# Tail of an encoder with a feed-forward network on eight cores: the second tile's last steps by segments of 256 tokens

## The chip, the cores and the metric

One Trainium2 chip. The program runs on 8 cores at once, each with one batch of the input. The metric is the device time in microseconds (us) of the slowest core, and of several runs their median.

## The reference

The input x has 8 batches of 1024 tokens of 128 features. First a four-layer encoder with linear attention gives x1 = x + layernorm(encoder(layernorm(x))). Then the feed-forward network, which is all that the change touches:

```python
def _tlin(x, w, s):                      # w holds only -1, 0 and 1
    return einsum('bsi,oi->bso', x, w) * s
h = silu(_tlin(n, w1_w, w1_s)) * _tlin(n, w2_w, w2_s)     # n = layernorm(x1); 128 -> 512
h = gelu(_tlin(h, h1_w, h1_s), approximate=False)         # 512 -> 512
h = gelu(_tlin(h, h2_w, h2_s), approximate=False)         # 512 -> 512
y = _tlin(h, w3_w, w3_s)                                  # 512 -> 128
out = x1 + layernorm(y)
```

## The kernel before

A core holds its batch of 1024 tokens in SBUF. Work is cut in two tiles of 512 tokens (`TILES`, NT = 512), four segments of 256 (`SEGS`, SEG = 256, SPT = 2 to a tile) and eight chunks of 128 (`CH`). The 512 inner units of the network are four blocks of 128 (KB = 4). In the network features lie on the partitions and tokens on the columns, so an output block of a tile fills one PSUM bank (128 x 512 fp32).

Numbers are split into a high part and a remainder, so that matmuls in the short format give fp32 results: a tile `ahi`/`ghi` and a tile `alo`/`glo`. `exact` (line 909 and 912, with line 911 for general weights) multiplies a weight block with both. TensorE chooses by a flag between two bodies of instructions: the one for weights that the short format holds exactly (two matmuls for each product; this one runs here), and a general one with three. Both are made by `pe_network`.

Each engine runs its instructions in the order in which the program issues them for it, and semaphores tie the engines together. The order of the tail is written out by hand in `pe_network` and in the blocks of the other engines. It is, in the kernel before, for the second hidden product and what follows (h2, then y):

- **TensorE**: h2 of tile 1, blocks 0 and 1; the output sum y of tile 0 (`pe_down(0)`); h2 of tile 1, block 2; the token products of segments 0 and 1 (`pe_out_tokens`, line 1036: y transposed and centred, by chunks, in fp32); h2 of tile 1, block 3; `pe_down(1)`, which waits for the remainder of each block of inner units (`g2lo_done`); the token products of segments 2 and 3.
- **ScalarE**: for each block the exact Gelu twice from the same bank, once to fp32 (`g32`, line 998) and once to the rounded high part (line 999); after the blocks 0 and 1 of tile 1 the copies of y of the segments 0 and 1 out of PSUM (`act_y`, line 1025); then the blocks 2 and 3; then the table load for ln and exp (line 1287); then the copies of y of segments 2 and 3, and for them the inverse standard deviation as exp(-0.5 ln(var + eps)) (`act_ry`, lines 770 and 772).
- **VectorE**: the remainder `g32 - ahi` of each block (line 1012); between blocks 2 and 3 of tile 1 the mean and variance of each token of tile 0 (`dve_y_stats(0)`, lines 838 and 843); after block 3 the results of segments 0 and 1 (`dve_out`, line 1052: y * rsqrt + x1); then the statistics of segments 2 and 3 together and their results.
- **GpSimd**: the inverse standard deviation of tile 0 in two small steps (`pool_ry(0)`, lines 778 and 780), once both segments' variances are there.
- **SP** (the queue of the transfers): one store of 128 KB for each segment (line 1128) when its result is ready (`ob_done`).

The banks of tile t are 4t to 4t + 3; y of a tile lies in bank 4t, the token products in the two banks behind it.

Of the kernel before, what the change touches and what calls it, by code (L numbers as in the profile page):

```python
# [10 lines left out]
ALU = mybir.AluOpType  # L11
ACT = mybir.ActivationFunctionType
# [3 lines left out]
CORES, T, D, H, L, HID = 8, 1024, 128, 16, 4, 512  # L16
P = 128
NT = 512
TILES = T // NT
SEG = 256  # L20
SEGS = T // SEG
SPT = NT // SEG
# [3 lines left out]
KB = HID // P  # L26
# [10 lines left out]
OG, OU, OH1, OH2, OD = 0, HID, 2 * HID, 2 * HID + KB * HID, 2 * HID + 2 * KB * HID  # L37
# [4 lines left out]
VS1, VB1, VS2, VB2, VBO, VB2F, VSF, VBF, VG, VU, VH1, VH2 = 0, 4, 8, 12, 16, 20, 24, 25, 26, 30, 34, 38  # L42
# [27 lines left out]
def encoder_ffn(nc, x, consts, embed, wpack, vecs, brow, fpack, out):  # L70
    with ExitStack() as ctx:
        def sb(name, shape, dt=F32, to=ctx):
            return to.enter_context(nc.sbuf_tensor(name, shape, dt))
# [9 lines left out]
        vec = sb("vec", [P, VCOLS])  # L83
# [6 lines left out]
        st, mv, rs = sb("st", [P, CH, 6]), sb("mv", [P, CH, 2]), sb("rs", [P, CH])  # L90
# [3 lines left out]
        ahi, alo = sb("ahi", [P, KB, T], F32R), sb("alo", [P, KB, T], F32R)  # L94
# [21 lines left out]
        ghi, glo = sb("ghi", [P, KB, T], F32R), sb("glo", [P, KB, T], F32R)  # L116
        g32 = sb("g32", [P, 4, NT])
        sg = sb("sg", [P, 4, NT])
        u, xn = sb("u", [P, T]), sb("xn", [P, T])
        yf, ob = sb("yf", [P, T]), sb("ob", [P, T])  # L120
# [4 lines left out]
        def bank(k):  # L125
            return banks[k][:, :]


        def sems(names):
            return [sem(n) for n in names.split()]  # L130
# [30 lines left out]
        h1_mm, g1_done, g1lo_done, h2_mm, g2_done, g2lo_done = sems("h1_mm g1_done g1lo_done h2_mm g2_done g2lo_done")  # L161
        y_mm, yf_done, yt_mm, yst_done, yag_done, vy_done, lny_done, ry_done, ob_done, stored = sems(
            "y_mm yf_done yt_mm yst_done yag_done vy_done lny_done ry_done ob_done stored")

        def tile(t):
            return slice(t * NT, (t + 1) * NT)

        def seg(s):
            return slice(s * SEG, (s + 1) * SEG)

        def part(s):

            return slice(s % SPT * SEG, (s % SPT + 1) * SEG)

        def seg_chunks(s):
            return range(s * SC, (s + 1) * SC)
# [370 lines left out]
        def pe_warm_up(n, k=WARM):  # L547

            for _ in range(n):
                nc.tensor.matmul(bank(k)[:, 0:P], ones[:, :], ones[:, :], start=True, stop=True)  # L550
# [196 lines left out]
        def sc(a, s):  # L747
            return a[:, s * SC:(s + 1) * SC]
# [83 lines left out]
        def dve_token_stats(segs, src, stats, mean_var, source_done, stats_done, aggr_done, first=0):  # L832

            dve = nc.vector
            for s in segs:
                dve.wait_ge(source_done, s + 1)
                for c in seg_chunks(s):
                    last = dve.bn_stats(stats[:, c, :], src(c))
                last.then_inc(stats_done, 1)
            for s in segs:  # L840
                dve.wait_ge(stats_done, s - first + 1)
                for c in seg_chunks(s):
                    last = dve.bn_aggr(mean_var[:, c, :], stats[:, c, :])
                last.then_inc(aggr_done, 1)
# [62 lines left out]
        def exact(pe, out_ap, lo, w, xh, xl, start, stop):  # L907

            pe.matmul(out_ap, fhi[:, w], xh, start=start, stop=False)  # L909
            if lo is not None:  # L910
                pe.matmul(out_ap, lo[:, w], xh, start=False, stop=False)
            return pe.matmul(out_ap, fhi[:, w], xl, start=False, stop=stop)  # L912
# [49 lines left out]
        def pe_hidden(t, lo, w0, hi, low, lo_done, done, ks, blocks):  # L962

            pe = nc.tensor
            for k in ks:
                pe.wait_ge(*lo_done(k))
                for m in blocks:
                    w = slice(w0 + k * HID + m * P, w0 + k * HID + (m + 1) * P)
                    last = exact(pe, bank(4 * t + m), lo, w, hi[:, k, tile(t)], low[:, k, tile(t)], k == 0, k == KB - 1)
                    if k == KB - 1:  # L970
                        last.then_inc(done, 1)
# [6 lines left out]
        def pe_hidden2(t, lo, blocks):  # L978

            for m in blocks:  # L980
                pe_hidden(t, lo, OH2, ghi, glo, lambda k: (g1lo_done, KB * t + k + 1), h2_mm, range(KB), range(m, m + 1))
# [7 lines left out]
        def act_hidden(t, vs, mm, hi, done, slot_free, blocks=range(KB)):  # L989

            act = nc.scalar
            for m in blocks:
                n = KB * t + m
                act.wait_ge(mm, n + 1)

                act.wait_ge(*slot_free(n))
                scale = vec[:, vs + m:vs + m + 1]
                act.activation(g32[:, n % 4, :], bank(4 * t + m), ACT.Gelu, scale=scale)  # L998
                act.activation(hi[:, m, tile(t)], bank(4 * t + m), ACT.Gelu, scale=scale).then_inc(done, 1)

        def act_hidden1(t):
            act_hidden(t, VH1, h1_mm, ghi, g1_done, lambda n: (grlo_done[n], 2) if n < KB else (g1lo_done, n - KB + 1))

        def act_hidden2(t, blocks):
            act_hidden(t, VH2, h2_mm, ahi, g2_done, lambda n: (g1lo_done, KB + n + 1) if n < KB else (g2lo_done, n - KB + 1), blocks)

        def dve_hidden_lo(t, hi, low, ready, done, blocks=range(KB)):
            dve = nc.vector
            for m in blocks:
                n = KB * t + m  # L1010
                dve.wait_ge(ready, n + 1)
                dve.tensor_tensor(low[:, m, tile(t)], g32[:, n % 4, :], hi[:, m, tile(t)], ALU.subtract).then_inc(done, 1)

        def pe_down(t, lo):
            pe = nc.tensor
            for k in range(KB):
                pe.wait_ge(g2lo_done, KB * t + k + 1)
                w = slice(OD + k * D, OD + (k + 1) * D)
                last = exact(pe, bank(4 * t), lo, w, ahi[:, k, tile(t)], alo[:, k, tile(t)], k == 0, k == KB - 1)
            last.then_inc(y_mm, 1)  # L1020

        def act_y(s):
            act = nc.scalar
            act.wait_ge(y_mm, s // SPT + 1)
            act.activation(yf[:, seg(s)], bank(4 * (s // SPT))[:, part(s)], ACT.Copy).then_inc(yf_done, 1)

        def yt(c):

# [7 lines left out]
                last = pe.matmul(yt(c), yf[:, xcols(c)], gdown[:, :], start=True, stop=True)  # L1036
            last.then_inc(yt_mm, 1)

        def dve_y_stats(t):
            dve_token_stats(range(t * SPT, (t + 1) * SPT), yt, st, mv, yt_mm, yst_done, yag_done)  # L1040

        def pool_ry(t):
            pool_rsqrt(ry, mv, slice(t * TC, (t + 1) * TC), yag_done, SPT * (t + 1), vy_done, t + 1, ry_done, SPT)
# [1 line left out]
        def act_ry(s):  # L1045
            act_rsqrt(ry, sc(mv, s)[:, :, 1], 1.0, yag_done, lny_done, ry_done, s, SPT)
# [8 lines left out]
        def pe_network(lo):  # L1055
            pe_xnt(0)
            pe_warm_up(KEEP_WARM // 4)
            pe_xnt(1)
            pe_final(3)
            pe_gated(0, lo, range(KB))  # L1060
            pe_hidden1(0, lo, range(KB - 1))
            pe_xnt(2)
            pe_xnt(3)
            pe_hidden1(0, lo, range(KB - 1, KB), range(2))
            pe_gated(1, lo, range(2))

            pe_hidden1(0, lo, range(KB - 1, KB), range(2, KB))
            pe_gated(1, lo, range(2, KB))
            pe_hidden1(1, lo, range(2), range(2))
            pe_hidden1(1, lo, range(2), range(2, KB))  # L1070
            pe_hidden1(1, lo, range(2, KB))
            pe_hidden2_first(lo)
            pe_hidden2(1, lo, range(2))
            pe_down(0, lo)
            pe_hidden2(1, lo, range(2, 3))
            pe_out_tokens(0)
            pe_out_tokens(1)
            pe_hidden2(1, lo, range(3, KB))
            pe_down(1, lo)
            pe_out_tokens(2)  # L1080
            pe_out_tokens(3)

        with nc.Block() as block:
# [92 lines left out]
            def _(act):  # L1176
# [9 lines left out]
                for l in range(L):  # L1186
# [38 lines left out]
                    n = 2 * l + 1  # L1225
# [56 lines left out]
                act_hidden2(0, range(KB))  # L1282
                act_hidden2(1, range(2))
                act_y(0)
                act_y(1)
                act_hidden2(1, range(2, KB))
                act.preload_act_table_set("natural_log_exp_and_others")
                act_y(2)
                act_y(3)
                act_ry(2)  # L1290
                act_ry(3)

            @block.vector
            def _(dve):
# [131 lines left out]
                for t in range(TILES):  # L1426
                    dve_hidden_lo(t, ghi, glo, g1_done, g1lo_done)
                dve_hidden_lo(0, ahi, alo, g2_done, g2lo_done)
                dve_hidden_lo(1, ahi, alo, g2_done, g2lo_done, range(KB - 1))
                dve_y_stats(0)  # L1430
                dve_hidden_lo(1, ahi, alo, g2_done, g2lo_done, range(KB - 1, KB))
                dve_out(0)
                dve_out(1)
                dve_y_stats(1)
                dve_out(2)
                dve_out(3)

# [140 lines left out]
```

## Time and profile before

| | |
|---|---|
| median of 3 runs | 187.75 us (187.74 to 187.82) |
| profiled execution, its own time | 186.56 us |
| its span, slowest core | 184.8 us (all cores 183.1 to 184.8) |
| TensorE matmuls busy | 171.2 us, 93% of the span |
| TensorE weight loads busy | 143.4 us, 78% |
| VectorE busy | 140.6 us, 76% |
| ScalarE busy | 128.3 us, 69% |
| GpSimd busy | 74.5 us, 40% |

Busy shares are means over the whole span. The span is the time from the first to the last instruction of a core; the execution's own time has in addition what lies around it. The chain of waits is followed back from the last instruction: each piece is what the one behind it had to wait for. In the timeline a row is one instruction, or several of the same kind in a row (x4), and the time in brackets is how long the engine had been idle before it.

### The profile page before, as it was taken

What the parts mean: (1) busy time and instruction counts of PE and PEld (TensorE: products, weight loads), DVE (VectorE), ACT (ScalarE), POOL (GpSimd) and SP (SyncE); (2) the same over time, 40 slices, a digit from 0 to 9 for tenths busy, and PEclk for the clock granted to TensorE, in tenths of its full rate; (3) what the DMA queues carried; (4) which work ended last, traced back from release to release, by engine and by line L of the source; (5) the groups of instructions that cost most, each with busy time, mean ns of one, the idle gap of its engine ahead of it and who ended that gap; (6) DMA issues with size and microseconds to landing.
All of it is one profiled execution on the core that took longest, in us unless ns stands there. A gap on an engine that the chain in (4) does not pass through costs nothing.

```text
span 184.8 us, 3107 instructions; the slowest of 8 cores (183.1 to 184.8 us)
## 1 busy us (share of the span) xinstructions
PE 171.2 (93%) x970; PEld 143.4 (78%) x970; DVE 140.6 (76%) x357; ACT 128.3 (69%) x324; POOL 74.5 (40%) x100
## 2 busy tenths in 40 slices
PE   7789999999999999999999999997989889999970
PEld 7668878879978778978889868997857668888840
DVE  6875976996886998987889876986688483555354
ACT  2456676867976856976887876859580489998461
POOL 2373347374567373486456537101566020000020
PEclk9999999999999999999999999999699999999999
DMA  3899714000023000000000000000000000000011
GB/s 104 225 310 329 260 26 151 4 0 0 2 49 125 2 0 0 5 0 0 0 0 4 2 0 0 4 0 5 0 0 0 0 0 4 0 2 0 0 56 58
DMA packets 2904, 7.97 MB, mean 43 GB/s; under 512 B 452, under 2 KB 1220, under 8 KB 2760
## 3 DMA queue, kind: packets, MB, share of 16 engines
q1 hardware_dynamic: 2744, 7.75, 13.8%
q8 instruction: 8, 0.13, 0.3%
q14 instruction: 8, 0.07, 0.1%
q10 hardware_dynamic: 144, 0.02, 0.1%
HBM read 7.25 MB, written 0.52 MB: 42 GB/s over the span
## 4 chain that ended last, share of the span: by engine, by line
PE 68%; DVE 16%; ACT 9%; DMA 3%; issue 2%; POOL 0%; DVEq 0%; ACTq 0%
PE bank L909 9%; PE bank L592 9%; PE bank L912 8%; DVE alo L392 5%; PE bank L648 4%; PE bank L676 4%; PE bank L580 3%; PE bank L657 3%; PE bank L698 3%; PE bank L699 3%; DMA vec<-vecs 3%; PE bank L621 2%; PE bank L623 2%; PE bank L622 2%; PE bank L615 2%
## 5 line engine op out<-in xcount | busy, mean ns | idle before, releaser
L340 POOL TENSOR_TENSOR hlo<-hf,hhi 127x256 fp32r<-127x256 f32 x28 | 20.5, 740 | 14.5 <-DVE hf L333 13.7
L528 POOL TENSOR_TENSOR wlo<-wall,whi 128x512 fp32r<-128x512 f32 (+1 forms) x12 | 14.3, 1191 | 18.1 <-ACT whi L438 18.1
L459 ACT ACTIVATE bank<-bank 128x256 f32<-128x256 f32 x32 | 11.7, 365 | 12.2 <-PE bank L592 11.9
L323 DVE TENSOR_TENSOR hhi<-xc,bank 127x256 fp32r<-127x256 f32 x32 | 13.4, 418 | 8.6 <-ACT bank L464 8.3
L592 PE MATMUL bank<-sq,ones 128*128 128x256 f32 x64 | 19.0, 399 | 1.0 <-ACT sq L453 0.8
L392 DVE SCALAR_TENSOR_TENSOR alo<-bank,ahi 128x512 fp32r<-128x512 f32 x32 | 19.6, 677 | 0.0
L501 ACT ACTIVATE ahi<-bank 128x512 fp32r<-128x512 f32 x32 | 16.5, 603 | 3.6 <-PE bank L707 3.6
L909 PE MATMUL bank<-ahi,fhi 128*128 128x512 f32 x40 | 16.0, 401 | 2.4 <-POOL alo L960 0.9
L621 PE MATMUL bank<-ahi,whi 128*128 128x256 f32 (+1 forms) x52 | 16.9, 326 | 0.4 <-DVE alo L392 0.4
L698 PE MATMUL bank<-hhi,whi 128*128 128x256 f32 x64 | 17.2, 305 | 0.1
L453 ACT ACTIVATE sq<-xc 128x256 f32<-128x256 f32 x27 | 10.9, 413 | 9.0 <-DVE xc L398 5.4
L622 PE MATMUL bank<-ahi,wlo 128*128 128x256 f32 (+1 forms) x52 | 15.9, 305 | 0.0
L623 PE MATMUL bank<-alo,whi 128*128 128x256 f32 (+1 forms) x52 | 15.9, 305 | 0.0
L699 PE MATMUL bank<-hhi,wlo 128*128 128x256 f32 x64 | 15.7, 281 | 0.0
L912 PE MATMUL bank<-alo,fhi 128*128 128x512 f32 x40 | 15.6, 391 | 0.0
L515 POOL TENSOR_TENSOR sq<-xc 128x256 f32<-128x256 f32 x9 | 5.5, 612 | 20.9 <-DVE xc L398 9.0
L544 POOL TENSOR_TENSOR flo<-fw,fhi 128x512 fp32r<-128x512 f32 x11 | 13.8, 1277 | 0.0
L998 ACT ACTIVATE g<-bank,vec 128x512 f32<-128x512 f32 x16 | 11.5, 718 | 3.3 <-PE bank L912 3.2
L592 PEld LDWEIGHTS bank<-sq,ones 128*128 128x128 f32 x64 | 10.2, 189 | 4.6 <-ACT sq L453 3.2
L698 PEld LDWEIGHTS bank<-hhi,whi 128*128 128x128 f32 x64 | 12.1, 189 | 1.5 <-DVE hf L333 0.8
L909 PE MATMUL bank<-ghi,fhi 128*128 128x512 f32 x32 | 12.6, 395 | 0.0
L912 PE MATMUL bank<-glo,fhi 128*128 128x512 f32 x32 | 12.6, 392 | 0.0
(164 smaller groups left out, 496.7 us busy)
## 6 DMA issues: line engine op xcount, KB each, us to landing
fw<-fpack SPq DMA_DIRECT2D x1, 2816.0 KB, 16.0
wall<-wpack SPq DMA_DIRECT2D x3, 448.0 KB, 4.4
wall<-wpack SPq DMA_DIRECT2D x4, 320.0 KB, 6.9
xt<-x SPq DMA_DIRECT2D x2, 256.0 KB, 4.7
emb<-embed SPq DMA_DIRECT2D x2, 256.0 KB, 5.4
out<-ob SPq DMA_DIRECT2D x4, 128.0 KB, 1.8
wall<-wpack SPq DMA_DIRECT2D x1, 256.0 KB, 8.5
wall<-wpack SPq DMA_DIRECT2D x1, 192.0 KB, 4.5
```

The source lines that it names most:

```text
L340: engine.tensor_tensor(feats(hlo)[:, seg(s)], product, feats(hhi)[:, seg(s)], ALU.subtract).then_inc(lo_done[s], 1)
L392: dve.scalar_tensor_tensor(alo[:, m, tile(t)], bank(4 * t + m), 0.0, ahi[:, m, tile(t)], ALU.max, ALU.subtract).then_inc(rlo_done, 1)
L501: act.activation(ahi[:, m, tile(t)], bank(4 * t + m), ACT.Relu).then_inc(rhi_done, 1)
L528: pool.tensor_tensor(wlo[:, l % 2, cols], wall[:, l % 2, cols], whi[:, l % 2, cols], ALU.subtract).then_inc(done, 1)
L592: pe.matmul(rstd(j, s), ones[:, :], sq[:, seg(s)], start=True, stop=True).then_inc(var_done, 1)
L621: pe.matmul(out_ap, lhi, rhi, start=start, stop=False)
L622: pe.matmul(out_ap, llo, rhi, start=False, stop=False)
L623: return pe.matmul(out_ap, lhi, rlo, start=False, stop=stop)
L698: pe.matmul(o, whi[:, l % 2, w1_cols(m)], hhi[:, seg(s)], start=s % SPT == 0, stop=False)
L699: pe.matmul(o, wlo[:, l % 2, w1_cols(m)], hhi[:, seg(s)], start=False, stop=False)
L909: pe.matmul(out_ap, fhi[:, w], xh, start=start, stop=False)
L912: return pe.matmul(out_ap, fhi[:, w], xl, start=False, stop=stop)
```

## The change

The last block (3) of inner units of tile 1 and all that follows it for this tile is done by segments of 256 tokens, each with its own instructions, banks (`TAIL` for the block's sums, `YLAST` for y) and semaphore counts:

- TensorE sums block 3 for segment 2 and then for segment 3, then y for segment 2 and for segment 3, each matmul on 256 columns.
- ScalarE does the two Gelus of block 3 by segment, then copies y of segments 2 and 3; the table load for ln and exp comes after these copies.
- VectorE does the remainder of block 3 by segment, and the statistics of segment 2 and of segment 3 one after the other, no longer both statistics first and both aggregates then. The statistics of tile 0 are put ahead of the remainder of block 2.
- GpSimd and SP keep their instructions.

```diff
--- before.py
+++ after.py
@@ -998,6 +998,42 @@
                 act.activation(g32[:, n % 4, :], bank(4 * t + m), ACT.Gelu, scale=scale)
                 act.activation(hi[:, m, tile(t)], bank(4 * t + m), ACT.Gelu, scale=scale).then_inc(done, 1)
 
+        TAIL = {2: 7, 3: 3}
+        YLAST = {2: 4, 3: 0}
+
+        def pe_hidden2_tail(s, lo):
+
+            pe = nc.tensor
+            if s == SEGS - 1:
+                pe.wait_ge(g2_done, KB)
+            for k in range(KB):
+                w = slice(OH2 + k * HID + (KB - 1) * P, OH2 + k * HID + KB * P)
+                last = exact(pe, bank(TAIL[s])[:, 0:SEG], lo, w, ghi[:, k, seg(s)], glo[:, k, seg(s)], k == 0, k == KB - 1)
+            last.then_inc(h2_mm, 1)
+
+        def act_hidden2_tail(s):
+            act = nc.scalar
+            act.wait_ge(h2_mm, 2 * KB + s - SPT)
+            act.wait_ge(g2lo_done, KB)
+            scale = vec[:, VH2 + KB - 1:VH2 + KB]
+            act.activation(g32[:, KB - 1, part(s)], bank(TAIL[s])[:, 0:SEG], ACT.Gelu, scale=scale)
+            act.activation(ahi[:, KB - 1, seg(s)], bank(TAIL[s])[:, 0:SEG], ACT.Gelu, scale=scale).then_inc(g2_done, 1)
+
+        def dve_hidden2_tail(s):
+            dve = nc.vector
+            dve.wait_ge(g2_done, 2 * KB + s - SPT)
+            dve.tensor_tensor(alo[:, KB - 1, seg(s)], g32[:, KB - 1, part(s)], ahi[:, KB - 1, seg(s)], ALU.subtract).then_inc(g2lo_done, 1)
+
+        def pe_down_tail(s, lo):
+            pe = nc.tensor
+            o = bank(YLAST[s])[:, 0:SEG]
+            for k in range(KB):
+                w = slice(OD + k * D, OD + (k + 1) * D)
+                n = KB + k + 1 + (s - SPT if k == KB - 1 else 0)
+                pe.wait_ge(g2lo_done, n)
+                last = exact(pe, o, lo, w, ahi[:, k, seg(s)], alo[:, k, seg(s)], k == 0, k == KB - 1)
+            last.then_inc(y_mm, 1)
+
         def act_hidden1(t):
             act_hidden(t, VH1, h1_mm, ghi, g1_done, lambda n: (grlo_done[n], 2) if n < KB else (g1lo_done, n - KB + 1))
 
@@ -1021,8 +1057,9 @@
 
         def act_y(s):
             act = nc.scalar
-            act.wait_ge(y_mm, s // SPT + 1)
-            act.activation(yf[:, seg(s)], bank(4 * (s // SPT))[:, part(s)], ACT.Copy).then_inc(yf_done, 1)
+            act.wait_ge(y_mm, 1 if s < SPT else s)
+            y = bank(0)[:, part(s)] if s < SPT else bank(YLAST[s])[:, 0:SEG]
+            act.activation(yf[:, seg(s)], y, ACT.Copy).then_inc(yf_done, 1)
 
         def yt(c):
 
@@ -1036,8 +1073,8 @@
                 last = pe.matmul(yt(c), yf[:, xcols(c)], gdown[:, :], start=True, stop=True)
             last.then_inc(yt_mm, 1)
 
-        def dve_y_stats(t):
-            dve_token_stats(range(t * SPT, (t + 1) * SPT), yt, st, mv, yt_mm, yst_done, yag_done)
+        def dve_y_stats(*segs):
+            dve_token_stats(segs, yt, st, mv, yt_mm, yst_done, yag_done)
 
         def pool_ry(t):
             pool_rsqrt(ry, mv, slice(t * TC, (t + 1) * TC), yag_done, SPT * (t + 1), vy_done, t + 1, ry_done, SPT)
@@ -1075,8 +1112,10 @@
             pe_hidden2(1, lo, range(2, 3))
             pe_out_tokens(0)
             pe_out_tokens(1)
-            pe_hidden2(1, lo, range(3, KB))
-            pe_down(1, lo)
+            pe_hidden2_tail(2, lo)
+            pe_hidden2_tail(3, lo)
+            pe_down_tail(2, lo)
+            pe_down_tail(3, lo)
             pe_out_tokens(2)
             pe_out_tokens(3)
 
@@ -1283,10 +1322,12 @@
                 act_hidden2(1, range(2))
                 act_y(0)
                 act_y(1)
-                act_hidden2(1, range(2, KB))
-                act.preload_act_table_set("natural_log_exp_and_others")
+                act_hidden2(1, range(2, 3))
+                act_hidden2_tail(2)
+                act_hidden2_tail(3)
                 act_y(2)
                 act_y(3)
+                act.preload_act_table_set("natural_log_exp_and_others")
                 act_ry(2)
                 act_ry(3)
 
@@ -1426,12 +1467,15 @@
                 for t in range(TILES):
                     dve_hidden_lo(t, ghi, glo, g1_done, g1lo_done)
                 dve_hidden_lo(0, ahi, alo, g2_done, g2lo_done)
-                dve_hidden_lo(1, ahi, alo, g2_done, g2lo_done, range(KB - 1))
-                dve_y_stats(0)
-                dve_hidden_lo(1, ahi, alo, g2_done, g2lo_done, range(KB - 1, KB))
+                dve_hidden_lo(1, ahi, alo, g2_done, g2lo_done, range(2))
+                dve_y_stats(0, 1)
+                dve_hidden_lo(1, ahi, alo, g2_done, g2lo_done, range(2, 3))
+                dve_hidden2_tail(2)
+                dve_hidden2_tail(3)
                 dve_out(0)
                 dve_out(1)
-                dve_y_stats(1)
+                dve_y_stats(2)
+                dve_y_stats(3)
                 dve_out(2)
                 dve_out(3)
 
```

## Rows read from the trace of the kernel before

**Rows 1.** Cores: span from first to last instruction, mean granted clock.

```profile
core 7: 184.8 us, clock 0.991
```

**Rows 2.** Chain of waits, 172 to 186 us: start us, us, what.

```profile
173.06 0.89 PE bank L1036 x8
173.96 0.23 PE bank L909
...
175.56 0.24 PE bank L912
...
175.83 0.69 ACT g L998
176.51 0.59 ACT ahi L999
...
177.13 0.70 DVE alo L1012
...
177.87 0.51 PE bank L909
...
178.65 0.39 ACT yf L1025
...
179.08 0.73 PE bank L1036 x4
...
179.83 0.94 DVE st L838 x4
...
180.96 0.21 ACT ry L770
...
181.43 0.61 DVE ob L1052 x2
```

**Rows 3.** Timeline, 170.5 to 186 us: start us, us, engine, line, op.

```profile
174.40 0.69 DVE L1012 TENSOR_TENSOR alo<-g,ahi 128x512 fp32r<-128x512 f32 x1 [3.02 <-ACT ahi L999]
...
176.41 0.68 ACT L999 ACTIVATE ahi<-bank,vec 128x512 fp32r<-128x512 f32 x1
...
176.60 1.01 POOL L780 TENSOR_TENSOR ry<-ry,half_neg 128x4 f32<-128x4 f32 x1
...
177.11 1.28 ACT L1287 ACT_TABLE_LOAD   x1
...
177.74 1.12 DVE L1052 SCALAR_TENSOR_TENSOR ob<-bank,ry,xt 128x128 f32<-128x128 f32 x4
...
181.43 1.13 DVE L1052 SCALAR_TENSOR_TENSOR ob<-bank,ry,xt 128x128 f32<-128x128 f32 x4 [0.37 <-ACT ry L772]
```

**Rows 4.** Timeline of TensorE, 117 to 127.5 us.

```profile
123.81 0.28 PE L622 MATMUL bank<-ahi,wlo 128*128 128x256 f32 x1
...
126.32 0.28 PE L623 MATMUL bank<-alo,whi 128*128 128x256 f32 x1
```

**Rows 5.** Groups of weight loads, shapes apart: count, busy us, mean ns, idle us.

```profile
L622 PEld LDWEIGHTS bank<-ahi,wlo 128*128 128x128 f32 x52 | 9.8, 188 | 0.7
```

**Rows 6.** Groups of ScalarE, shapes apart: count, busy us, mean ns, idle us.

```profile
L501 ACT ACTIVATE ahi<-bank 128x512 fp32r<-128x512 f32 x32 | 16.5, 603 | 3.6 <-PE bank L707 3.6
...
L1025 ACT ACTIVATE yf<-bank 128x256 f32<-128x256 f32 x4 | 1.3, 381 | 0.8 <-PE bank L912 0.8
```

**Rows 7.** Groups of VectorE, shapes apart.

```profile
L1012 DVE TENSOR_TENSOR alo<-g,ahi 128x512 fp32r<-128x512 f32 x8 | 5.5, 692 | 7.6 <-ACT ahi L999 7.6
...
L904 DVE TENSOR_TENSOR hlo<-bank,hhi 128x256 fp32r<-128x256 f32 x4 | 1.7, 422 | 1.2 <-ACT hhi L899 1.2
```

**Rows 8.** Timeline of VectorE, 136 to 153 us: one segment's statistics and aggregates.

```profile
139.89 0.47 DVE L838 BATCH_NORM_STATS2 st<-xt 128x6 f32<-128x128 f32 x2
140.40 0.25 DVE L843 BATCH_NORM_AGGREGATE mv<-st 128x2 f32<-128x6 f32 x2
```

**Rows 9.** Timeline of ScalarE, 150.5 to 153.6 us.

```profile
152.19 1.28 ACT L1279 ACT_TABLE_LOAD   x1
153.49 0.69 ACT L998 ACTIVATE g<-bank,vec 128x512 f32<-128x512 f32 x1
```

## The prediction

> **What bounds the kernel now.** I read the spans of the cores first: the slowest core of the profiled execution needs 184.8 us [rows 1], its whole time is 186.56 us, and the median of the runs is 187.75 us. I take a difference in the span as the same difference in the median. The change touches only the last dozen us, so everything before about 173 us is taken as it stands.
>
> Next comes the chain of waits over the end [rows 2]. From the token products at 173.06 it runs on TensorE through the second tile's last unit block, and then it goes round all engines, one after the other: two Gelus, VectorE's subtraction, the last two matmuls of the output sum, the copy of y, the token products, the statistics, ln and exp, the result. Nothing on it waits for a DMA before the store. From 175.80, where the block is summed, until the logarithm at 180.96 it takes 5.16 us, and TensorE works only part of this: it has six matmuls of the output sum to put beside the Gelus, then it stands still until 177.87. After y is summed at about 178.63, another 2.33 us pass until that logarithm.
>
> The timeline of all engines over the same stretch shows what lies beside the chain [rows 3]: the table load of ScalarE (1.28 us from 177.11) runs while the chain is on VectorE and TensorE, and the first tile's four results (1.12 us from 177.74) too. Both are free today.
>
> **TensorE's part.** Removed: sixteen matmuls of 512 columns (eight for unit block 3, eight for the output sum; the exact network needs two for each product). Added: thirty-two of 256 columns. The 512 ones succeed each other by 0.23 us [rows 2], eight of them filling 173.96 to 175.80. The nearest row for the new ones is the last encoder layer's second product, also weights against 256 token columns with a new weight block for each matmul: from the second to the twenty-fourth, 22 steps take 126.32 - 123.81 = 2.51 us, 0.114 us each [rows 4]. Splitting therefore costs nothing in columns. From 173.96, by groups of eight (0.91 us): segment 2's block is summed at 174.87, segment 3's at 175.78, y(2) at 176.69, y(3) at 177.61, if nothing stalls.
>
> A rule speaks against this: the Trainium skill, "TensorE: Matmul & The Clock Gate", section "Part 3: Packing small matmuls", says that weight loads overlap with matmuls in flight only when the row groups differ, and here every load takes all rows. By that rule the new matmuls would be spaced by a load and a matmul, and the change would lose. The trace disagrees: such a load takes 188 ns [rows 5], and the matmuls to which these loads belong are spaced by 114 ns.
>
> **Do the pieces arrive in time?** A Gelu of 256 columns isn't in the trace. ScalarE's PSUM read takes 603 ns at 512 columns (L501) and 381 ns at 256 (the copies of y), so half the columns save 222 ns [rows 6]; a Gelu of 512 takes 0.69 us and the next starts about 0.58 later [rows 2]. I take 0.47 us, 0.36 us from start to start; the bounds are half of 0.69 and the whole of it. VectorE's subtraction takes 692 ns at 512 and 422 ns at 256 [rows 7], and the next instruction starts 0.08 us before its end. Handovers are 0.02 to VectorE and ScalarE, 0.04 to TensorE [rows 2].
> - Segment 2: Gelus from 174.89, the second ends at 175.72, the subtraction at 176.16. Its user, the seventh matmul of y(2), comes at 175.78 + 6 x 0.114 = 176.46. Slack 0.26 after the handover.
> - Segment 3: Gelus from 175.80, end 176.63, subtraction until 177.07. Its user comes at 176.69 + 0.68 = 177.37. Slack 0.26 again.
>
> So the cover that is lacking now (six matmuls, 1.4 us) becomes a whole segment's eight plus six, and the stall goes. y(3) is there at 177.61 in place of 178.63: 1.02 us.
>
> **Moved on VectorE.** The first tile's statistics are put ahead of the subtraction of unit block 2. They wait for the token products, the first half at about 173.06 + 0.45; the subtraction is queued behind them. Four statistics take 0.94 [rows 2] and the four aggregates some 0.36, bounded by two of them, which end 0.76 after their segment's start [rows 8]; so they are done at about 174.75 and the subtraction starts there, not at 174.40 [rows 3], ending 175.45. Its user, the fifth matmul of y(2), comes at 176.24. Free, with 0.75 us to spare. GpSimd's rsqrt for the first tile starts with the aggregates, about 1.4 us earlier; its last step (1.01 us from 176.60 today [rows 3]) then ends at about 176.2, so the first tile's results start behind segment 3's subtraction at 177.0 and end at 178.1. Their stores leave SP's queue earlier, far from the last ones.
>
> **The table load.** It is moved from behind the last Gelu to behind the last copy of y, and so from beside the chain onto it: the logarithm is queued behind it. Copy of segment 2: 176.71 to 177.09, free. Copy of segment 3: 177.63 to 178.02 (0.39 [rows 2]). Load: 178.04 to 179.32. Logarithm of segment 2: 179.34.
>
> What has it to beat? The token products of segment 2 are queued behind y(3), and end at 177.61 + 0.45 = 178.06 (half of the 0.89 [rows 2]); VectorE is busy with the first tile's results until about 178.1, then a segment's statistics take 0.76 [rows 8]: ready at 178.86, 0.46 before the load's end. Segment 3: copy done 178.02, products 0.73 after a handover [rows 2], 178.79; statistics 178.81 to 179.57; its logarithm would issue at about 179.68. So the table load becomes the last wait. It costs about 0.46 us against a load that is hidden.
>
> A rule gives it a higher price: the Trainium skill, "ScalarE: Activation LUTs", section "What ACT_TABLE_LOAD costs", counts some 1.38 us of draining besides the 1.28 us load. By it the whole gain would be about 0.2 us. The earlier switch to Gelu disagrees: the load ends at 153.47, and the next Gelu starts at 153.49 [rows 9]; before the load at 177.11 the last Gelu ended at 177.09 [rows 3].
>
> **Sum.** The logarithm comes at 179.34 in place of 180.96: 1.62 us (1.02 of TensorE's stall and restart; 0.60 since 2.33 us of copy, products and statistics become 1.73 us of copy and load). The rest (exp, the results of two segments, the last store) is the same instructions at the same distance; the four result instructions of the last two segments take 1.13 [rows 3] as before and the store's landing isn't touched. 184.8 - 1.6 = 183.2 us of span; 187.75 - 1.62 = **186.1 us**.
>
> **Rivals.**
> - **Small instructions are dear.** If Gelu and subtraction of 256 columns take as long as of 512, segment 3's Gelus run from 176.05, the second ends at 177.32, the subtraction at 178.03, and two matmuls restarted after a stop take 0.75 [rows 2] less two times 0.114: y(3) at 178.59, 0.98 later. 1.62 - 0.98 = 0.64 gained: 187.1 us. Against: rows 6 and 7.
> - **VectorE becomes the bound.** If the first tile's results start no earlier than today's 177.74 (GpSimd late), they end at 178.86, segment 2's statistics at 179.56, segment 3's at 180.23, its exp at 180.68, its result at 181.31 in place of 180.93: 186.5 us. For: the slack of segment 3's statistics is only 0.11. Against: GpSimd waits for nothing but the aggregates.
> - **The load costs double on its path.** Everything as forecast, but with the table switch costing 2 x 1.28 when something is queued right behind it: 1.62 - 1.28 = 0.34 gained, 187.4 us, not to be told from no change. The page on ScalarE is near to it. Against: rows 9.
> - **Slower: weight loads set TensorE's pace.** If in this run of thirty-two the 188 ns of a weight load [rows 5] are the step, y(3) comes at 173.96 + 32 x 0.188 = 179.98, 2.37 late, and as the table load starts only behind its copy, all of it shows: 188.5 us. It decides from a step of 0.114 + 1.62 / 32 = 0.165 us. For: each weight block is loaded twice as often as today. Against: rows 4, the same loads at 0.114. The page on TensorE is near to it.
>
> **How the numbers follow.** Forecast 0.68; VectorE 0.09; dear instructions 0.08; double load 0.06; weight loads 0.09. About 0.2% (0.38 us) is what a measurement of this kernel can tell from no change. Faster: 0.68 + 0.09 + 0.08 = 0.85; same 0.06; slower 0.09. The range reaches from 185.8 (all slacks hold and handovers save 0.3 more) to the dear instructions' 187.1, and holds the first three, 0.85.
>
> **What would show it.** TensorE without a gap from the first segment's block to y(3), with steps near 0.114, would confirm the first term; idle before the seventh matmul of either output sum names the dear instructions. In the chain of waits the table load should stand between the copy of y and the logarithm, which should wait for nothing else; a logarithm waiting for VectorE's aggregates means that VectorE is the bound. Steps of 0.165 or more, or a gap around the table load, make the prediction wrong.

## The result, and the profile after

The changed kernel takes 185.62 us (median of 6 runs, against 187.59 us for the kernel before, also of 6): ratio 0.9892, 95% interval 0.9856 to 0.9927, so it is faster by 2.0 us, by the interval 187.59 x 0.0073 = 1.4 to 187.59 x 0.0144 = 2.7. One of the six runs of the changed kernel took 195.1 us with one half of the chip's cores at a lower clock; the ratio leaves it out, and so do the comparisons below with such runs. The forecast was 186.1 us within 185.8 to 187.1: the direction holds, the size is near, and the measured time lies 0.2 us below the range.

The profiled execution took 185.5 us. Its cores, with span and mean granted clock (an excerpt of the view that answers to rows 1):

```profile
core 3: 183.5 us, clock 0.984
...
core 6: 183.8 us, clock 0.984
core 7: 181.8 us, clock 0.994
```

The slowest core is 6, with a span of 183.8 us, 1.0 us less than the slowest one of before [rows 1]. But six of the eight cores need only about 182. Keep this in mind; the end of this section comes back to it. The chain of waits at the end of core 6 (start us, us, what), to be read against rows 2:

```profile
173.48 0.89 PE bank L1073 x8
174.37 0.12 PE bank L909
...
178.06 0.13 PE bank L912
...
178.22 0.38 ACT yf L1062
...
178.62 1.28 ACT L1330
...
179.91 0.21 ACT ry L770
...
180.38 0.61 DVE ob L1089 x2
```

Between the end of the token products of tile 0 (173.48 + 0.89 = 174.37) and the copy of y(3) there is nothing but TensorE: thirty-two matmuls one after the other until 178.19. The standstill before the last two matmuls [rows 2, the gap to 177.87] is gone. Then come copy, table load, logarithm, exp and results. The timeline of the same core shows what the other engines do meanwhile:

```profile
175.10 0.66 DVE L1048 TENSOR_TENSOR alo<-g,ahi 128x512 fp32r<-128x512 f32 x1
...
175.73 0.47 ACT L1020 ACTIVATE ahi<-bank,vec 128x256 fp32r<-128x256 f32 x1
...
175.96 1.01 POOL L780 TENSOR_TENSOR ry<-ry,half_neg 128x4 f32<-128x4 f32 x1
...
176.23 0.43 DVE L1025 TENSOR_TENSOR alo<-g,ahi 128x256 fp32r<-128x256 f32 x1 [0.47 <-ACT ahi L1020]
...
176.67 0.46 ACT L1020 ACTIVATE ahi<-bank,vec 128x256 fp32r<-128x256 f32 x1
...
177.17 0.42 DVE L1025 TENSOR_TENSOR alo<-g,ahi 128x256 fp32r<-128x256 f32 x1 [0.51 <-ACT ahi L1020]
...
177.51 1.12 DVE L1089 SCALAR_TENSOR_TENSOR ob<-bank,ry,xt 128x128 f32<-128x128 f32 x4
...
177.78 0.28 PE L909 MATMUL bank<-ahi,fhi 128*128 128x256 f32 x1
...
178.66 0.49 DVE L838 BATCH_NORM_STATS2 st<-bank 128x6 f32<-128x128 f32 x2
179.19 0.25 DVE L843 BATCH_NORM_AGGREGATE mv<-st 128x2 f32<-128x6 f32 x2
...
179.93 0.25 DVE L843 BATCH_NORM_AGGREGATE mv<-st 128x2 f32<-128x6 f32 x2
...
180.26 0.19 ACT L770 ACTIVATE ry<-mv 128x2 f32<-128x2 f32 x1
```

Both halves of the block pass through ScalarE and VectorE while TensorE works: the remainder of segment 3 is done at 177.17 + 0.42 = 177.59, and its user, the seventh matmul of y(3), starts at 177.78. The statistics of segment 2 are complete at 179.19 + 0.25 = 179.44, while the logarithm starts at 179.91, right behind the load.

A measure that holds for every core: D, the time from the end of the token products of tile 0 to the logarithm of segment 2.

| | before | forecast | after |
|---|---|---|---|
| token products of tile 0 end, to y(3) summed | 4.67 | 3.65 | 3.82 |
| y(3) summed, to logarithm | 2.33 | 1.73 | 1.72 |
| D | 7.00 | 5.38 | 5.54 |

D is 6.99 to 7.01 us on all eight cores before and 5.53 to 5.55 on all eight after, and the last result ends 8.6 and 7.14 us behind the token products. So the tail is shorter by **1.46 us**, and whichever two cores are compared, by 1.44 to 1.48.

That isn't 1.97 us, the difference of the medians. The rest isn't in the tail: the slowest core of before had its token products done at 173.95 us, that of after at 174.37, while the other cores of both are between 172.3 and 174.1. When a core gets there is a matter of the 172 us ahead, which the change doesn't touch, and the time of an execution is that of the slowest of eight. Three of the experiments are about this.

### The profile page after: what moved, and what is told of

Its sections match the earlier page's. It is cut to its first block, busy times and chain, and to the rows that moved or that the text cites. A ratio compares the mean times of both kernels' runs of the same rounds, so it can differ in the third digit from the quotient of the medians.

```text
span 183.8 us, 3143 instructions; the slowest of 8 cores (181.8 to 183.8 us)
## 1 busy us (share of the span) xinstructions
PE 172.3 (94%) x986; PEld 146.0 (79%) x986; DVE 141.1 (77%) x358; ACT 129.0 (70%) x326; POOL 74.7 (41%) x100
## 4 chain that ended last, share of the span: by engine, by line
PE 71%; DVE 15%; ACT 9%; issue 2%; POOL 1%; DVEq 0%; ACTq 0%; POOLq 0%
PE bank L909 9%; PE bank L592 9%; PE bank L912 8%; DVE alo L392 5%; PE bank L648 4%; PE bank L676 4%; PE bank L580 4%; PE bank L550 4%; PE bank L657 3%; PE bank L698 3%; PE bank L699 3%; PE bank L621 2%; PE bank L623 2%; PE bank L622 2%; PE bank L615 2%
## 5 line engine op out<-in xcount | busy, mean ns | idle before, releaser
L459 ACT ACTIVATE bank<-bank 128x256 f32<-128x256 f32 x32 | 11.7, 365 | 12.3 <-PE bank L592 11.9
L909 PE MATMUL bank<-ahi,fhi 128*128 128x512 f32 (+1 forms) x44 | 16.3, 377 | 1.7 <-POOL alo L960 0.9
L912 PE MATMUL bank<-alo,fhi 128*128 128x512 f32 (+1 forms) x44 | 16.0, 371 | 0.0
L909 PE MATMUL bank<-ghi,fhi 128*128 128x512 f32 (+1 forms) x36 | 13.0, 370 | 0.0
L912 PE MATMUL bank<-glo,fhi 128*128 128x512 f32 (+1 forms) x36 | 12.9, 367 | 0.0
L464 ACT ACTIVATE bank<-bank 128x256 f32<-128x256 f32 x32 | 11.9, 373 | 0.7
```

## The experiments

All are judged by D where a part of the tail is in question; all eight cores of a run agree in it within 0.03 us. Four of the kernels (the load in its old place, the two with the statistics, the narrow matmuls alone) were run once, at 185.3 to 186.2 us; these single times decide nothing and aren't used.

**The changed kernel once more** (no edit).

> The changed kernel itself, timed against the kernel before once more. D is the time from the end of the token products of segments 0 and 1 to the logarithm of segment 2: 7.00 us on each core before, 5.54 us on each core after, so the change is worth 1.46 us by the trace. Theory (the change is worth this and nothing else; the rest of the first comparison came from how long the slowest core needed up to its token products, which the change doesn't touch): D = 5.54 again and a ratio near 1 - 1.46 / 187.6 = 0.992. Rival (the change gives something outside this stretch too): a ratio near the first one's 0.989, with the token products ending earlier than before on the undisturbed cores.

D is 5.54 us on all cores. The time is 185.42 us, that of before 187.41; ratio 0.9909, interval 0.9875 to 0.9942. Both 0.992 (the tail alone) and 0.989 lie in it, so this alone doesn't decide. But the spans of single cores do better than their maximum: of 88 core spans of this kernel (eleven runs) the median is 182.2 us, of 128 of the kernel before 183.7, a difference of 1.5; the smallest ones are 181.6 and 183.0, a difference of 1.4. The slowest core of a run, however, lies 1.3 us above the median core here (183.5) and 1.9 us for the kernel before (185.6). What a slow core is made of is seen in this run, by cores and by stretches (busy us of each engine; the column PEclk is TensorE's granted clock):

```profile
core 1: 183.6 us, clock 0.985
...
core 3: 182.9 us, clock 0.999
...
core 5: 181.8 us, clock 1.000
```

```profile
core 1: us, PE busy (x) PEld busy (x) DVE busy (x) ACT busy (x) POOL busy (x), PEclk, DMA share, GB/s
...
128.00:130.00 2.00, 1.01 (x7) 0.86 (x8) 1.36 (x6) 1.66 (x8) 0.07 (x1) 1.00 0.05 12
130.00:132.00 2.00, 2.00 (x11) 2.00 (x11) 1.31 (x6) 1.67 (x2) 0.66 (x1) 0.54 0.00 0
132.00:134.00 2.00, 2.00 (x7) 1.53 (x7) 1.23 (x6) 0.27 (x2) 1.56 (x3) 0.61 0.00 0
```

```profile
128.00:130.00 2.00, 0.88 (x9) 0.82 (x8) 0.81 (x4) 1.87 (x11) 0.00 (x0) 1.00 0.05 12
130.00:132.00 2.00, 1.56 (x13) 1.29 (x13) 1.45 (x6) 1.39 (x4) 0.73 (x1) 1.00 0.00 0
132.00:134.00 2.00, 2.00 (x9) 1.63 (x10) 1.88 (x10) 1.36 (x2) 1.39 (x3) 1.00 0.00 0
```

Core 1, above, has 1.01 us of TensorE work from 128 to 130 us, where TensorE waits for the first normalised tokens, and from 130 on it is granted 0.54 and 0.61 on average, that is the lower of the two levels (1.2 and 2.4 GHz) for most of the stretch. Core 3, below, has the same standstill and keeps full speed. Where the clock falls, the token products of tile 0 come at 173.8 to 174.2 us; of the five other cores four have them at 172.3 to 172.6 and core 3 at 173.55. Core 3 is late from the start: its GpSimd waits 4.35 us for the first small transfer, that of the four 2.45 to 3.25.

**The table load in its old place.**

```diff
+                act.preload_act_table_set("natural_log_exp_and_others")
                 act_y(2)
                 act_y(3)
-                act.preload_act_table_set("natural_log_exp_and_others")
```

> Only the table load is moved: to where the kernel before has it, between the last Gelu and the copies of y. Theory (the load ends last, but on its new place it costs only some 0.46 us, and on the old one it would hold back the copy of y(2), as there is no stall left for it to hide in): load from 2.78 to 4.06 us behind the token products of tile 0, copy of y(2) until 4.47, products 0.73, statistics 0.76: D = 6.0, half a microsecond more than 5.54. Rival (the load on the path is a plain loss of the change): D = 5.07, where the statistics of segment 2 end now.

D is 6.07 to 6.08 us (theory 6.0, rival 5.07), and the last result ends 0.68 us later than in the changed kernel. The chain of waits:

```profile
175.80 0.48 ACT g L1019
...
176.66 1.28 ACT L1328
...
177.95 0.39 ACT yf L1062
...
179.14 0.51 DVE st L838 x2
```

The load runs at 176.66, straight behind the last Gelu, and the copy of y(2) has to wait for its end; copy, products and statistics follow one after the other. Without the old standstill the old place isn't free any more, and behind the copies is the cheaper of the two that were tried.

**The statistics of segments 2 and 3 together.**

```diff
-                dve_y_stats(2)
-                dve_y_stats(3)
+                dve_y_stats(2, 3)
```

> The changed kernel with the statistics of segments 2 and 3 taken together again (all four statistics, then the four aggregates). Theory (by segments they end 0.46 us ahead of the table load, so this part of the change is worth only what goes beyond that): the statistics of segment 3 wait for its products, 5.0 us behind the token products of tile 0, then 0.5 and 0.16 us: D = 5.7, 0.2 us more than 5.54. Rival (statistics by segments are a main part of the gain): D = 6.0 or more.

D is 5.70 to 5.71: 0.17 us are what the statistics by segments bring in the changed kernel. The chain now goes through VectorE, not through the load:

```profile
178.27 0.73 PE bank L1073 x4
...
179.02 0.49 DVE st L838 x2
179.51 0.16 DVE mv L843 x2
...
179.70 0.21 ACT ry L770
```

**The statistics by segments alone, in the kernel before.**

```diff
-                dve_y_stats(1)
+                dve_y_stats(2)
+                dve_y_stats(3)
```

> The kernel before with one part of the change alone: the statistics of segments 2 and 3 one after the other; unit block 3 and y by the tile, the table load in its old place. Theory: the aggregates of segment 2 come 0.94 + 0.16 - 0.76 = 0.34 us earlier, D = 6.66 instead of 7.00, and the end 0.2 us earlier, as segment 3's logarithm then waits for its own. Rival (the statistics don't matter without the rest): D = 7.0.

D is 6.68 to 6.69 in place of 7.00, and the last result ends 0.16 us earlier (8.44 in place of 8.60). The aggregates of segment 2 no longer stand behind segment 3's statistics:

```profile
178.03 0.39 ACT yf L1025
...
179.22 0.51 DVE st L838 x2
...
179.74 0.25 DVE mv L843 x2
```

The same edit is thus worth 0.31 us in D on the kernel before and 0.17 us on top of the other parts.

**Narrow matmuls alone, in the kernel before.** Unit block 3 and y are cut in halves of 256 columns, and nothing else waits or runs by halves (the two new functions and the banks of `act_y` are left out, the comments are added here):

```diff
-            pe_hidden2(1, lo, range(3, KB))
-            pe_down(1, lo)
+            pe_block_halves(lo)      # bank 7: first all of segment 2, then all of 3
+            pe_down_halves(lo)       # for each block of units: segment 2, then 3 (banks 4, 0)
```

> The kernel before with the sixteen matmuls of unit block 3 and of y cut in two of 256 columns each, and nothing else: the Gelus, the remainder and the waits stay by the tile. Theory (narrow matmuls bring nothing by themselves, the gain is that the second half covers the first half's way through ScalarE and VectorE): the block takes 16 x 0.119 = 1.90 instead of 1.84 us, the standstill stays, and D = 7.1. Rival (the narrower instructions are the gain): D below 6.9.

D is 7.05 to 7.06. The narrow matmuls cost 0.06 us and bring nothing; the standstill behind VectorE's remainder stays where it was:

```profile
176.74 0.70 DVE alo L1012
...
177.48 0.39 PE bank L909
...
178.11 0.13 PE bank L912
```

**TensorE kept at work ahead of the network.** Four idle matmuls fill the standstill, in the changed kernel and in the kernel before:

```diff
-WARM_UP, KEEP_WARM = 11, 8
+WARM_UP, KEEP_WARM, FILL = 11, 8, 4
...
         def pe_network(lo):
+            pe_warm_up(FILL)
             pe_xnt(0)
```

> The changed kernel with four more idle matmuls of 128 columns (0.11 us a pass, eight passes) just ahead of the first transpose of the network, where TensorE waits 1.1 us for VectorE at about 127.4 us. Theory (the spread of the slowest core, and with it the half microsecond by which the first comparison went beyond the tail's 1.46 us, comes from cores whose TensorE is granted half speed for some us from about 130 us, behind that standstill; it has nothing to do with the change): no core at half speed there, token products of tile 0 at 172.2 to 173.5 us on all cores, a median of about 184.8 us against 185.4 for the changed kernel, and D = 5.54 still. Rival (the half speed has another cause): as many cores at half speed as without.

> The kernel before with the same four idle matmuls, so that the change can be weighed without those cores. Theory: this kernel and the changed one with the fill differ by the tail alone, 1.46 us: if the changed one takes 184.8 us, this one takes 186.3, a ratio of 0.992. Rival (the change also spares the slowest core something in the tail or elsewhere, 2 us in all): a ratio of 0.989 or less.

The changed kernel with the fill takes 184.80 us (0.9862 of the kernel before, 0.9835 to 0.9889), the kernel before with it 186.27 us (0.9976, 0.9949 to 1.0003; its gain is not clear of nothing). D stays as it was, 5.52 to 5.55 and 6.99 to 7.01. The medians differ by 1.47 us, their ratio is 184.80 / 186.27 = 0.9921: what the theory gives for the tail alone. No interval was taken for this ratio, and the single runs spread over 1.9 and 2.0 us, so that these two medians alone don't rule out the rival's 0.989. In the fill's profile TensorE of core 0 is at work from 128 to 130 us, and it keeps full speed behind that, as on the seven other cores and on all eight of the filled kernel before:

```profile
128.00:130.00 2.00, 2.00 (x19) 1.81 (x18) 1.25 (x5) 1.44 (x7) 0.45 (x1) 1.00 0.06 12
130.00:132.00 2.00, 1.85 (x13) 1.59 (x12) 1.62 (x8) 1.59 (x2) 0.85 (x2) 1.00 0.00 0
132.00:134.00 2.00, 2.00 (x11) 1.59 (x10) 1.74 (x6) 1.69 (x3) 1.02 (x3) 1.00 0.00 0
```

In the seven runs of the filled changed kernel no core had a mean clock under 0.991 (56 core spans), while in twelve of the sixteen runs compared of the changed kernel without the fill at least one had 0.986 or less. Those twelve took 184.9 to 187.0 us, the other four 184.45 to 184.80. In the kernel before the mean doesn't tell as clearly: its core 7 [rows 1], which was granted 0.54 from 130 to 132 us, has 0.991, and in the filled kernel before fourteen of 96 cores have 0.990 or 0.991, but none of these has a span above 183.8 us.

The expectation missed on one point: core 6 of the filled changed kernel reached its token products only at 174.99 us, at full granted clock. It is late from the start, where its GpSimd waited 4.08 us for the first small transfer; core 0, below, waited 2.30:

```profile
6.01 0.62 POOL L254 TENSOR_SCALAR kbc<-ones,vec 128x128 f32<-128x128 f32 x1 [4.08 <-DMA vec<-vecs]
```

```profile
4.24 0.62 POOL L254 TENSOR_SCALAR kbc<-ones,vec 128x128 f32<-128x128 f32 x1 [2.30 <-DMA vec<-vecs]
```

These two signs go with all late cores among the 80 of the ten profiled executions: seven with the fall of the clock have their token products at 173.8 to 174.4 us, fourteen at full granted clock whose GpSimd waited 3.9 us or more at 173.1 to 175.0, and the other 59 (3.8 or less) at 172.2 to 173.0. So there are two sources of a late core, the clock and the start. The fill removes the first; the second goes with the wait for the first transfer, and was not tried apart.

**The work spread over three engines.** The load goes back behind the last Gelu; VectorE copies y, and ScalarE and GpSimd make the results of segments 0 and 1 (new functions and SP's waits are left out, the comments are added here):

```diff
-                act_y(2)
-                act_y(3)
                 act.preload_act_table_set("natural_log_exp_and_others")
+                act_out(0)               # y * rsqrt, out of PSUM
+                act_out(1)
...
-                dve_out(0)
-                dve_out(1)
+                dve_y(2)                 # copies of y
+                dve_y(3)
...
                 pool_ry(0)
+                pool_out(0)              # + x1
+                pool_out(1)
```

> A further version: the table load goes back behind the last Gelu, VectorE copies y of segments 2 and 3 in place of ScalarE, and the results of segments 0 and 1 are made by ScalarE (times the inverse deviation) and GpSimd (plus x1) in place of VectorE. Theory (with load, copies and first results on three engines, only TensorE's stream and one segment's statistics are left ahead of the logarithm): copy of y(3) until 4.25 us behind the token products of tile 0, products of segment 2 by 4.28, statistics by 5.06: D = 5.08, and the last result ends at 6.9 instead of 7.14. Rival (ScalarE and GpSimd with the first results get in the way, of the logarithm or of the last store): D = 5.5 or more.

D is 5.17 to 5.18 (theory 5.08) and the last result ends at 6.96 to 6.98, 0.17 us before the changed kernel's. The load is off the chain, and VectorE with its statistics is on it:

```profile
178.85 0.53 PE bank L1093 x4
...
179.40 0.51 DVE st L840 x2
...
180.65 0.25 DVE mv L845 x2
180.90 0.49 DVE ob L1109 x2
```

The time, 185.48 us (ratio 0.9896, 0.9862 to 0.9931), can't be told from the changed kernel's: from the last result to the end of the span there are 2.39 to 2.91 us in place of 2.2 to 2.8. The stores of segments 0 and 1 come later and land closer to the last ones; that this takes the 0.17 us back is argued and was not tried apart. The fastest version measured is the changed kernel with the fill. That it beats the changed kernel itself is likely but not shown: the two were timed against the kernel before on different occasions and chips, and the intervals overlap by a little.

## Why the prediction was partly wrong

**The range failed at its first step**, the sentence that takes a difference in the span as the same difference in the median, with "everything before about 173 us is taken as it stands". For one core that is true: D changes by 1.46 us on each. For the median of runs, each the slowest of eight cores, it isn't: the five runs compared behind the result go from 184.62 to 186.21 us, because some cores arrive at the tail one to two us late. I gave the range 0.3 us below the forecast, for handovers, and nothing for this; the three runs of before that I had agreed within 0.1 us, and I took that for the spread. The 0.2% that I held for what a measurement can tell was too small too: the interval came out 0.35% to either side. More runs of the same kernel before lay between 185.59 and 187.92 us. Had the two filled kernels been compared, the difference would have been 1.47 us, and 187.75 - 1.47 = 186.3 us would have been inside.

Of the 0.51 us between the forecast (187.75 - 1.62 = 186.13) and the measured 185.62, 0.16 is the base, as the kernel before had 187.59 in the comparison, and 0.51 is what the medians differ by beyond the tail (1.97 - 1.46); the term below takes back 0.16. So the forecast came out near partly by luck: it gave the tail more than it brought, and left out a difference that went the same way. Why the medians differ by that 0.51 is only known in part. The changed kernel's slowest core lies 1.3 us above its median core, that of the kernel before 1.9 in one comparison and 1.4 (185.1 against 183.7) in the one with the filled kernels. In the first of these the slowest core of the kernel before had a mean clock of 0.992 or more in nine of sixteen runs, above the 0.991 of the traced core whose clock fell, so the fall of the clock alone doesn't explain it; which part is chance stays open.

**One term of the sum was mis-sized.** I took 0.114 us a step for the thirty-two matmuls; they took (178.19 - 174.37) / 32 = 0.119. So y(3) comes 3.82 us behind the token products, not 3.65, and the gain of this term is 0.85 us, not 1.02. The row I chose [rows 4] was the nearest in form, yet the fastest: the first product of the same layer in the kernel before (lines 698 and 699), a moment earlier, steps more slowly (timeline of TensorE, 116 to 119 us, the first and the eighth matmul of eight in a row):

```profile
117.05 0.28 PE L698 MATMUL bank<-hhi,whi 128*128 128x256 f32 x1
...
117.88 0.28 PE L699 MATMUL bank<-hhi,wlo 128*128 128x256 f32 x1
```

That is 0.83 us for seven steps, 0.119 each. Both rows should have been bounds. With 0.119 in place of 0.114 the sum is 1.62 - 32 x 0.005 = 1.46.

**Most of the rest of the working held, with its numbers.** The Gelu of 256 columns takes 0.47 us, the next starts 0.37 to 0.38 behind it, the remainder takes 0.42 to 0.43: forecast 0.47, 0.36, 0.42. The slack for segment 3's remainder is 0.19 less the handover of 0.04, forecast 0.26: a matmul needs its operands when it starts, at 177.78 in the timeline, and the sum counted it where the chain does, at 177.94. The table load became the last wait: 178.62 to 179.90, logarithm at 179.91, with the statistics of segment 2 there at 179.44, 0.46 us ahead of the load's end, forecast 0.46. Segment 3's statistics are done at 180.18, its logarithm starts at 180.26: 0.08 of slack, forecast 0.11. VectorE's moved statistics end at about 175.18 and the remainder of block 2 starts at 175.10, so nobody waits for it. GpSimd's first step took 0.55 us in place of 0.20 and its second ended at 176.97, 0.4 us later than I had it; the results of tile 0 start behind the remainder at 177.51 anyway.

**The rivals.** Dear instructions: ruled out by the Gelu's 0.47. VectorE as the bound: no, but near; with both statistics together it is one, at 0.17 us. (Its 186.5 us took 0.70 and 0.67 us for a segment's statistics; with the 0.76 of [rows 8] it would have been 186.6.) The load at double price: load and logarithm follow each other by 0.01 us. The Trainium skill, "ScalarE: Activation LUTs", section "What ACT_TABLE_LOAD costs", adds a drain of some 1.38 us to each switch; the trace disagrees, here with the load on the chain itself. Weight loads as TensorE's pace: the step was 0.119, the load 0.19 long. The rule in "TensorE: Matmul & The Clock Gate", section "Part 3: Packing small matmuls", also of the Trainium skill, that loads overlap only with matmuls of other row groups, is contradicted here by the same numbers.

**What the parts are worth**, by D: narrow matmuls alone -0.06; statistics by segments alone 0.31, or 0.17 as the last part; the new place of the load 0.54 against the old one, once the standstill is gone. The second segment's matmuls as cover for the first one's way through ScalarE and VectorE are what removes the standstill; narrow matmuls without that cover change nothing, as the run with them alone shows. The earlier statistics of tile 0 were not tried apart; the chain of waits passes through them neither before nor after.

## What to carry to other kernels

When the last block of a pipeline goes round three engines, cut it so that one half's matmuls cover the other half's way round, and ask then which work lost its cover: here the table load had been free only because of the standstill. Before giving a range for a program on several cores, look at the spread of the cores' arrival at the changed stretch, and not only at the spread of a few medians; the median of the maximum of eight moved by 2.0 us here, where the tail of each core moved by 1.46. Where rows of one operation differ by 4%, and the sum has thirty-two of them, both rows are bounds.

## What was unexpected of the hardware

TensorE's clock fell to the lower level on seven of the 64 traced cores without the fill, behind a stretch (128 to 130 us) in which it had worked 0.9 to 1.4 us of 2; such a core reached the tail about 1.5 us later. The 57 cores that kept the higher level had worked 0.85 to 1.7 us there, so the standstill alone doesn't decide it. With eight passes of idle matmuls in that standstill none of the 16 traced cores fell. On the two latest cores at full granted clock (175.0 us, core 6 with the fill and core 1 of the work spread over three engines) six idle matmuls from 8.5 us took 1.49 us, where core 0 has 0.83 for its six; why stays open. GpSimd's sum of two 128x4 tiles took 0.20 us in the kernel before and 0.55 us after, where VectorE's remainder of 0.66 us runs at the same time, on all eight cores of either run; that one causes the other was not tried. The step of a 256-column matmul lies between 0.113 and 0.120 us in different stretches of one execution, at full granted clock; what sets it stays open.
